# Norm products over 64 columns, and a quantised layer rounded on turned rows in two halves

## What was changed

In the delta layer each norm product moves 64 columns of the constants: two runs of 32, each of which ends in one of the two wanted ones; the results fill one PSUM bank, of which DVE reads every 32nd column. In the quantised layer the rows are scaled and rounded in turned form (rows on partitions, where the scale is one value per partition), then turned back; everything is cut in two halves of two batches; ACT scales the weights, multiplies and shifts them by the rounding constant, and subtracts it again; the row of scales goes to DRAM and comes back broadcast to all partitions; the maxima of the first weight are taken inside the leading norm's block; the last four tiles of the residual add move from POOL to DVE.

Removed lines of the quantised layer (they stand in the listing above), declarations of semaphores and blank lines are left out as "...":

```diff
--- before.py
+++ after.py
@@ -25,6 +25,7 @@
 STEPS_OF_TURN = 4 * (TAPS - 2) + 13 + 2 + 1
 LN_EPS, RMS_EPS, L2_EPS = 1e-5, 1e-6, 1e-6
 KEEP_BUSY = 4
+SS_OF_TILE = 64
 KEEP_FIRST = (4 * P, 2 * P)
 PROJECT_AT = (1, 2, 4)
@@ -100,7 +101,7 @@
         return self.const[:, at:at + n]
-def layer_norm(k, load=None, clear=()):
+def layer_norm(k, load=None, clear=(), then=None):
     nc, ln, n = k.nc, k.ln, k.norms
@@ -129,6 +130,8 @@
             for t in range(NT):
                 dve.tensor_scalar(k.x_res[:, t, :], k.x_res[:, t, :], mv[:, t, 0:1], rstd[:, t:t + 1],
                                   ALU.subtract, ALU.mult).then_inc(ln["normed"], 1)
+            if then is not None:
+                then(dve)
         @block.gpsimd
         def _(pool):
@@ -458,9 +461,10 @@
                 pe.wait_ge(sq_added, t + 1)
                 pe.wait_ge(raw_done, t * 4 + 3)
                 assert C_LT == C_UT + P
-                middle = k.const[:, C_UT + P // 2 - 1:C_LT + P // 2:P]
+                middle = k.const[:, C_UT + P // 2 - SS_OF_TILE // 2:C_UT + P // 2 - SS_OF_TILE // 2 + 2 * P]\
+                    .rearrange("p (w n) -> p w n", w=2)[:, :, 0:SS_OF_TILE // 2]
                 for tile in range(NT):
-                    done = pe.matmul(ps[:, 0, 2 * tile:2 * tile + 2], sq[:, tile, :], middle, start=True, stop=True)
+                    done = pe.matmul(ps[:, 0, SS_OF_TILE * tile:SS_OF_TILE * (tile + 1)], sq[:, tile, :], middle, start=True, stop=True)
                 done.then_inc(ss_ready, 1)
             def project_z(t, *tiles, peeled=False):
@@ -1012,7 +1016,8 @@
                 dve.wait_ge(cur_ready, t + 1)
                 dve.wait_ge(ss_ready, t + 1)
-                dve.tensor_scalar(ss[:].rearrange("p t w -> p (t w)"), ps[:, 0, 0:2 * NT], L2_EPS, None, ALU.add)\
+                dve.tensor_scalar(ss[:].rearrange("p t w -> p (t w)"), ps[:, 0, SS_OF_TILE // 2 - 1:NT * SS_OF_TILE:SS_OF_TILE // 2],
+                                  L2_EPS, None, ALU.add)\
                     .then_inc(sse_ready, 1)
                 dve.wait_ge(sse_ready, t + 1)
                 dve.tensor_scalar(eps_q[q][:], ss[:, :, 1], RMS_EPS * P, None, ALU.mult)
@@ -1255,144 +1260,245 @@
     nc, ps = k.nc, k.ps
     EPS, QMAX = 1e-6, 127.0
     ROUND = 1.5 * 2.0 ** 23
+    TAIL, HT, HB = 4, NT // 2, B // 2
     k.ctxT = k.sb("ctxT", [P, B, S])
     with ExitStack() as own:
         sb = lambda n, s, dt=F32: k.sb(n, s, dt, own)
         vs, ws = sb("q_vs", [P, KT, B, S]), sb("q_ws", [P, KT, B, S])
+        vr, wr = sb("q_vr", [P, NT * KT * P]), sb("q_wr", [P, NT * KT * P])
         vq, wq = sb("q_vq", [P, KT, B, S], BF16), sb("q_wq", [P, KT, B, S], BF16)
         wT = sb("q_wT", [P, KT, B, S])
         amax, ratio, root, s, rs = (sb("q_" + n, [P, 2, KT * B]) for n in ("amax", "ratio", "root", "s", "rs"))
         top, sc, rsc = (sb("q_" + n, [P, 2, NT]) for n in ("top", "sc", "rsc"))
...
+        shift = sb("q_shift", [P, 2])
+        rows = [sb(f"q_row{n}", [P, P * NT]) for n in range(2)]
+        row = [sb(f"q_row_by_tile{n}", [P, NT, P]) for n in range(2)]
         gate, up, sg, a = (sb("q_" + n, [P, B, S]) for n in ("gate", "up", "sg", "a"))
         mix = sb("q_mix", [P, NT, D])
...
+        V = [k.xT[:].rearrange("p c (b s) -> p c b s", b=B), a[:].unsqueeze(1)]
+        W = [wT[:], k.ctxT[:].unsqueeze(1)]
         KTS = [KT, 1]
+        scales_dram = nc.dram_tensor("q_scales", [2, P, NT], F32, kind="Internal").ap()
         def load_first(sp):
             sp.dma_start(wT[:], k.dram["fsideT"]).then_inc(w_loaded, 16)
             sp.dma_start(k.ctxT[:], k.dram["ctxT"]).then_inc(k.ctx_loaded, 16)
...
+        def weight_maxima(dve):
+            dve.wait_ge(w_loaded, 16)
+            dve.tensor_reduce(amax[:, 1, 0:KT * B], wT[:].rearrange("p c b s -> p (c b) s"), AX.X, ALU.max, apply_absolute_value=True)
+            dve.memset(shift[:, 0:1], ROUND)
+            dve.memset(shift[:, 1:2], -ROUND)
+        layer_norm(k, load_first, clear=k.delta_sems, then=weight_maxima)
         block = own.enter_context(nc.Block())
+        def half_of(q, h, kt):
+            return ps[:, 4 * q + h * kt:4 * q + (h + 1) * kt, :].rearrange("p a n -> p (a n)")
+        def by_row(ap, kt):
+            return ap.rearrange("p (t n) -> p t n", n=kt * P)
+        def by_chunk(ap, kt):
+            return ap.rearrange("p (c n) -> p c n", c=kt)
+        def own_half(ap, h, kt):
+            return ap[:, h * HT * kt * P:(h + 1) * HT * kt * P]
+        def product_at(lin, b, q):
+            if lin == 0:
+                return ps[:, 2 * (b // HB) + q, (b % HB) * S:(b % HB + 1) * S]
+            return ps[:, 2 + 4 * (b // HB) + b % HB, q * D:(q + 1) * D]
+        @block.sync
+        def _(sp):
+            for lin in range(2):
+                sp.wait_ge(sc_ready, lin + 1)
+                sp.dma_start(scales_dram[lin], sc[:, lin, :]).then_inc(row_stored, 16)
+                sp.wait_ge(row_stored, 16 * lin + 16)
+                sp.dma_start(rows[lin][:], scales_dram[lin].rearrange("p t -> (p t)").partition_broadcast(P)).then_inc(row_loaded, 16)
         @block.vector
         def _(dve):
             steps = k.steps
...
             dve.wait_ge(k.ctx_loaded, 16)
...
             for lin in range(2):
                 kt = KTS[lin]
                 n = kt * B
...
+                flat_v = V[lin].rearrange("p c b s -> p (c b) s")
+                steps.done(dve, dve.tensor_reduce(amax[:, 0, 0:n], flat_v, AX.X, ALU.max, apply_absolute_value=True))
                 steps.done(dve, dve.tensor_scalar(amax[:, :, 0:n], amax[:, :, 0:n], EPS, None, ALU.max))
                 steps.done(dve, dve.reciprocal(ratio[:, 1, 0:n], amax[:, 1, 0:n]))
                 dve.tensor_tensor(ratio[:, 0, 0:n], amax[:, 0, 0:n], ratio[:, 1, 0:n], ALU.mult).then_inc(ratio_ready, 1)
                 dve.wait_ge(root_ready, lin + 1)
...
+                dve.tensor_scalar(s[:, 0, 0:n], root[:, 0, 0:n], EPS, None, ALU.max).then_inc(s_ready, 1)
+                dve.wait_ge(s_ready, lin + 1)
                 steps.done(dve, dve.reciprocal(rs[:, 0, 0:n], s[:, 0, 0:n]))
...
+                factor = rs[:, 0, 0:n].rearrange("p (c b) -> p c b", b=B)
+                for h in range(2):
+                    own_b = slice(h * HB, (h + 1) * HB)
+                    dve.tensor_tensor(vs[:, 0:kt, own_b, :], V[lin][:, :, own_b, :],
+                                      factor[:, :, own_b].unsqueeze(3).to_broadcast([P, kt, HB, S]), ALU.mult).then_inc(v_scaled, 1)
+                for q, sem in enumerate((v_turned, w_turned)):
+                    for h in range(2):
+                        dve.wait_ge(sem, 2 * lin + h + 1)
+                        ins = dve.tensor_reduce(top[:, q, h * HT:(h + 1) * HT], by_row(half_of(q, h, kt), kt), AX.X, ALU.max,
+                                                apply_absolute_value=True)
                 steps.done(dve, ins)
...
+                dve.tensor_scalar(sc[:], top[:], EPS, 1.0 / QMAX, ALU.max, ALU.mult).then_inc(sc_ready, 1)
+                dve.wait_ge(sc_ready, lin + 1)
+                dve.reciprocal(rsc[:], sc[:]).then_inc(rsc_ready, 1)
+                dve.wait_ge(rsc_ready, lin + 1)
+                def limit_w(h):
+                    dve.wait_ge(w_shifted, 2 * lin + h + 1)
+                    dve.tensor_scalar(own_half(wr, h, kt), own_half(wr, h, kt), ROUND + QMAX, ROUND - QMAX, ALU.min, ALU.max)\
+                        .then_inc(w_limited, 1)
+                def quantise_v(h):
+                    dve.wait_ge(v_back, 2 * lin + h + 1)
+                    dve.tensor_scalar(vq[:, 0:kt, h * HB:(h + 1) * HB, :].rearrange("p c b s -> p c (b s)"),
+                                      by_chunk(half_of(0, h, kt), kt), ROUND - QMAX, ROUND, ALU.max, ALU.subtract)\
+                        .then_inc(v_quantised, 1)
+                for h in range(2):
+                    steps.done(dve, dve.tensor_tensor(by_row(own_half(vr, h, kt), kt), by_row(half_of(0, h, kt), kt),
+                                                      rsc[:, 0, h * HT:(h + 1) * HT].unsqueeze(2).to_broadcast([P, HT, kt * P]),
+                                                      ALU.mult))
+                    dve.tensor_scalar(own_half(vr, h, kt), own_half(vr, h, kt), ROUND, ROUND + QMAX, ALU.add, ALU.min)\
+                        .then_inc(v_limited, 1)
+                limit_w(0)
+                quantise_v(0)
+                limit_w(1)
+                quantise_v(1)
                 if lin == 0:
...
+                    dve.tensor_reduce(amax[:, 1, 0:KTS[1] * B], k.ctxT[:], AX.X, ALU.max, apply_absolute_value=True)
+                dve.wait_ge(row_copied, lin + 1)
+                pair = lambda ap: ap.rearrange("p (t n) -> p t n", t=2)
                 if lin == 0:
...
+                    for h in range(2):
+                        dve.wait_ge(product, h + 1)
+                        for q, dst in enumerate((gate, up)):
+                            for b in range(h * HB, (h + 1) * HB):
```

(172 more changed lines are left out.)

## The program it belongs to

```python
def _l2norm(x, eps=1e-06):
    return x * jax.lax.rsqrt((x * x).sum(-1, keepdims=True) + eps)
...
query = _l2norm(query)
key = _l2norm(key)
```

```python
def _smooth_quant_linear(x, w):
    # x: [T, D] activations, w: [O, D] weights
    amax_x = jnp.max(jnp.abs(x), axis=0)
    amax_w = jnp.max(jnp.abs(w), axis=0)
    s = jnp.sqrt(jnp.maximum(amax_x, EPS) / jnp.maximum(amax_w, EPS))
    s = jnp.maximum(s, EPS)
    xs = x / s
    ws = w * s
    x_scale = jnp.maximum(jnp.max(jnp.abs(xs), axis=-1, keepdims=True), EPS) / QMAX
    w_scale = jnp.maximum(jnp.max(jnp.abs(ws), axis=-1, keepdims=True), EPS) / QMAX
    x_q = jnp.clip(jnp.round(xs / x_scale), -QMAX, QMAX)
    w_q = jnp.clip(jnp.round(ws / w_scale), -QMAX, QMAX)
    return x_q @ w_q.T * x_scale * w_scale.T

def _expert_forward(xe, guw, dw):
    h = _smooth_quant_linear(xe, guw)
    gate, up = jnp.split(h, 2, axis=-1)
    a = jax.nn.silu(gate) * up
    return _smooth_quant_linear(a, dw)

x = _layernorm(x + _L0_attn_ref(x, ...), axis=-1)
x = _layernorm(x + _L0_xattn_ref(x, fside_BxS2xS2_0, ctx_1024), axis=-1)
```

## Where the time went without the edit

| what | value |
|---|---|
| time, median of 3 runs (lowest to highest) | 1955.32 us (1932.37 to 1958.21) |
| time of the profiled execution / its span | 1946.61 us / 1944.8 us |
| mean granted TensorE clock | 0.946 |
| PE busy | 1785.4 us (92%) |
| DVE busy | 1257.4 us (65%) |
| ACT busy | 994.2 us (51%) |
| POOL busy | 132.6 us (7%) |

### One profiled run, no edit

The page is one execution under the profiler, slowest core; times in us unless marked ns, Lnnn a source line. Parts: engine busy times, 40 slices in busy tenths (PEclk is TensorE's granted clock), DMA queues, the critical chain, the costliest instruction groups (busy, mean ns, idle before and its releaser), DMA issues. The chain is left out here.

```text
span 1944.8 us, 29203 instructions
## 1 busy us (share of the span) xinstructions
PE 1785.4 (92%) x9780; PEld 1244.6 (64%) x9780; DVE 1257.4 (65%) x3261; ACT 994.2 (51%) x2293; POOL 132.6 (7%) x125
## 2 busy tenths in 40 slices
PE   6899999999999999999999765899999999999897
PEld 4577677667766766776676553555555566776654
DVE  5787788788878778877877658322223644454535
ACT  5676677677767667776766431211111344444411
POOL 1001001100101010010101000100000000000000
PEclk8998899999989889988988887899999999999999
DMA  2101110110111011111101100123322100000010
GB/s 89 33 15 27 38 21 25 34 39 17 30 33 40 12 29 40 18 27 35 39 6 23 23 33 0 56 66 94 94 84 70 30 25 28 14 22 5 20 41 30
DMA packets 135860, 68.19 MB, mean 35 GB/s; under 512 B 109744, under 2 KB 118448, under 8 KB 135472
## 3 DMA queue, kind: packets, MB, share of 16 engines
q1 hardware_dynamic: 135728, 66.45, 13.4%
HBM read 59.01 MB, written 7.41 MB: 34 GB/s over the span
## 5 line engine op out<-in xcount | busy, mean ns | idle before, releaser
L451 PE MATMUL ps<-xT,w_in 128*128 128x512 f32 x512 | 233.0, 604 | 13.3 <-DMA w_in<-in_w_in 7.1
L1485 PE MATMUL ps<-xT,m_w 128*128 128x512 f32 x400 | 180.0, 592 | 1.1 <-PEq L109 1.1
L451 PEld LDWEIGHTS ps<-xT,w_in 128*128 128x128 f32 x512 | 95.5, 193 | 119.2 <-issue 112.4
L1001 DVE SCALAR_TENSOR_TENSOR conv<-raw,conv_cur,conv 128x1020 f32<-128x1020 f32 (+2 forms) x96 | 122.3, 1275 | 43.8 <-ACT conv L759 41.5
L1522 ACT ACTIVATE m_sg<-ps 128x512 f32<-128x512 f32 x50 | 29.9, 597 | 219.3 <-PE ps L1485 219.3
L1565 DVE TENSOR_TENSOR m_mid<-ps,m_weight 128x512 f32<-128x512 f32 x44 | 30.4, 691 | 165.8 <-PE ps L1485 165.8
L1485 PEld LDWEIGHTS ps<-xT,m_w 128*128 128x128 f32 x400 | 75.8, 190 | 75.6 <-issue 73.1
L478 PE MATMUL ps<-w_z,xT 128*128 128x256 f32 x512 | 123.6, 379 | 0.0
L1001 DVE SCALAR_TENSOR_TENSOR vT<-raw,conv_cur,vT 128x1020 f32<-128x1020 f32 (+2 forms) x96 | 122.0, 1271 | 1.7
L638 PE MATMUL ps<-w_out,E 128*128 128x256 f32 x512 | 116.3, 381 | 0.0
L1038 DVE SCALAR_TENSOR_TENSOR Bm<-ps,c_neg,E 128x128 f32<-128x128 f32 x256 | 77.4, 343 | 51.9 <-PE ps L525 45.2
(11 more groups left out here) (295 smaller groups left out, 3847.5 us busy)
## 6 DMA issues: line engine op xcount, KB each, us to landing
m_w<-in_m_w SPq DMA_DIRECT2D x25, 384.0 KB, 3.3
w_in<-in_w_in SPq DMA_DIRECT2D x16, 512.0 KB, 4.0
m_weight<-m_comb_rows SPq DMA_DIRECT2D x20, 256.0 KB, 4.5
x_w<-in_x_w SPq DMA_DIRECT2D x8, 640.0 KB, 3.8
w_z<-in_w_in SPq DMA_DIRECT2D x16, 256.0 KB, 3.1
w_out<-in_w_out SPq DMA_DIRECT2D x16, 256.0 KB, 3.0
d_blocks_out<-blk_uu SPq DMA_DIRECT2D x16, 256.0 KB, 2.2
f_raw<-in_f_w SPq DMA_DIRECT2D x8, 384.0 KB, 3.2
```

The source lines that it names most:

```text
L451: done = pe.matmul(ps[:, 2 * (ct % 2) + h, :], w_in[:, c, ct * P:(ct + 1) * P], k.xT[:, c, h * 512:(h + 1) * 512], start=c == 0, stop=c == ...
L1001: ins = dve.scalar_tensor_tensor(to, src, conv_cur[:, w:w + 1], to, ALU.mult, ALU.add)
L1485: done = pe.matmul(ps[:, 4 + 2 * half + m, :], w_gu[q][:, m, c, :], k.xT[:, c, half * HALF:(half + 1) * HALF], start=c == 0, stop=c == KT - 1)
```

## Timing with the edit

New time over old: 0.9706, so faster.

| what | before | after |
|---|---|---|
| time, median (lowest to highest) | 1956.76 us (1932.37 to 1961.0), 4 runs | 1888.03 us (1886.97 to 1889.43), 4 runs |
| time of the profiled execution / span | 1946.61 / 1944.8 us | 1889.43 / 1887.6 us |
| mean granted TensorE clock | 0.946 | 0.973 |
| delta layer, from the start of the span to the next norm | 1149.7 us | 1106.5 us |
| quantised layer with its leading norm | 74.0 us | 56.3 us |

The two medians differ by 68.7 us, 3.5%. The ratio estimated from all these runs, which is not the quotient of the medians, is more cautious: 0.9706 with a 95% interval from 0.9656 to 0.9755, 2.9% faster. The three lower rows are differences of the times at which each norm block starts. In the profiled executions the delta layer gave 43.2 us, the quantised layer 17.8 us, and 3.7 us came back as a loss behind them: 57.2 us in all.

A forecast was written before the change was run, and what follows sets the result against it. TensorE was taken to bound the delta layer where the norm products act, VectorE the quantised layer; 1955 - 38 (clock falls) - 15 (quantised layer) = 1902 us, range 1880 to 1944.

The forecast's parts named there:

- 64 columns would cost nothing: Delta layer's norm burst: bound by weight loads, 1.95 us with 2 or 128 columns, so 64 should add no time.
- a fall costs 4.2 us: Delta layer, burst to next v product: 11.31 us when the granted clock falls, 7.15 us when not; 4.2 us lost.
- most falls, not all, would go: Delta layer: streaming 64 columns removes most clock falls behind norm bursts, 35 to 40 us of about 50 us.
- the strongest way to the other side: Delta layer: falls come from waits ahead of the burst and stay; 1940 us, within 2% (chance of within 2%: 0.36).
- about 15 us for the quantised layer: Quantised layer: halves, work moved to ScalarE and no diagonal products together save about 15 us.
- The first product: Quantised layer, start of the scaling to the end of this product: 29.0 us should become about 21.
- the second linear: Quantised layer's later linear stage: expected to save 5 to 7 us.
- the gating: Quantised layer: gating and silu done in halves, expected to save 1 to 2 us.
- the maxima moved into the norm: Quantised layer: taking the maxima inside the norm, expected to save 1 us.
- one serial chain: Quantised layer before the change: VectorE bounds it, on a single serial chain from 1157.67 to 1223.7.
- the scales through DRAM: Quantised layer: the scale row's store and load take about 5 us, mostly hidden.

## Review

### Why the prediction was right, and where its sizes were off

The change took the median from 1956.76 to 1888.03 us, and the main cause is the granted clock of TensorE in the delta layer. The prediction took 53 us off the kernel's time, 38 of them by the clock and 15 in the quantised layer; measured were 68.7 us between the medians and 57.2 us between the two profiled executions. The norm products of a turn are a burst of 16 instructions. With 2 columns in each the clock falls from 2.4 to 1.2 GHz (1.0 to 0.5 in the records) behind 10 of the 15 bursts that lie in the turns, and stays low for 7 to 14 us; with 64 columns it falls behind none. With the wide products alone the kernel took 1905.45 us and showed no fall, against 1952.71 us for the kernel before beside it: 47.3 us. With the new quantised layer alone it took 1933.99 us, 18.7 us less, and showed 13 falls.

The prediction said that 64 columns would cost nothing because the burst is bound by its weight loads, not by the columns. Right, nearly: 16 instructions took 1.95 us with 2 columns, 1.96 us with 16 and 2.00 us with 64, 0.05 us a turn.

It said that a fall costs 4.2 us, from one turn with a fall beside one without. Right: the delta layer of the profiled kernel before, with ten falls, took 43.2 us longer than that of the kernel after, with none: 4.3 us for each.

It said that most falls, not all, would go, 35 to 40 of some 50 us. This is the term that was mis-sized, and the step that held the forecast back: all went, and with the wide products alone the medians differ by 47.3 us. With 16 columns an instruction 8 falls were left. The columns could have told more. In a run with the narrow burst and one product of 512 columns put ahead of it as a filler, 1024 columns (two instructions of 512) took 0.97 us from the start of the filler to the next start; 16 instructions of 64 columns move as many, so by that estimate the array streams through about half of the 2 us of the wide burst, and through almost none of the narrow one. That 16 instructions of 128 columns took the same 1.95 us as 16 of 2 said as much ahead of the runs.

It named as the strongest way to the other side that the falls come from the waits ahead of the burst, and would stay. That is refuted by the wide products alone, which leave those waits where they were. Timeline of PE in the six microseconds ahead of a burst, in brackets the idle time before each group; first the kernel before, ahead of a burst with a fall, then with the wide products alone, ahead of a burst without one:

```profile
224.33 0.69 PE L549 MATMUL ps<-UT,rhs 128*64 128x64 f32 x16 [0.50 <-DVE UT L1139]
226.35 0.69 PE L549 MATMUL ps<-UT,rhs 128*64 128x64 f32 x16 [0.28 <-DVE UT L1139]
228.83 0.69 PE L581 MATMUL ps<-U,Xs 128*64 128x64 f32 x16 [0.55 <-DVE Xs L1098]
```

```profile
219.76 0.69 PE L551 MATMUL ps<-UT,rhs 128*64 128x64 f32 x16 [0.81 <-DVE UT L1141]
221.78 0.69 PE L551 MATMUL ps<-UT,rhs 128*64 128x64 f32 x16 [0.28 <-DVE UT L1141]
224.26 0.69 PE L583 MATMUL ps<-U,Xs 128*64 128x64 f32 x16 [0.55 <-DVE Xs L1100]
```

The waits are no shorter, and the falls are gone. Nor do these waits decide between the turns: ahead of the burst at 298 us of the kernel before, which has no fall, they are 0.49, 0.28 and 0.55 us. The narrow burst alone does not decide it either, as it is in every turn of the kernel before and 5 of 15 have no fall, and with the filler ahead of it 4 falls were left. What decides, burst by burst, the runs don't show.

The number of falls seems to change from run to run of one kernel too: over 13 runs of the kernel before the times went from 1939.73 us at a mean granted clock of 0.951 to 1968.21 us at 0.935, and over four of the kernel after only from 1886.97 us at 0.976 to 1889.43 us at 0.973. The falls themselves were counted in one execution of each.

The Trainium skill ("TensorE: Matmul & The Clock Gate", What's actually happening) says that "the default state is throttled, and activity releases the throttle", by how busy the array has been of late. The runs agree with activity as the cause, 10 falls against none with nothing changed but the columns that move and the read of their results; yet the busy time of the records is not that activity: in the window from 230 to 240 us of the kernel before PE is busy for 10.00 of 10.00 us at a clock of 0.54.

It said about 15 us for the quantised layer, the low end of its own terms, which add up to 15 to 18 us. The layer took 56.3 us instead of 74.0, 17.8 less. The first product was mis-sized, 28.9 to 18.9 us where 29 to 21 was forecast; the second linear, 5.9 us, the gating, 0.9 us, and the maxima moved into the norm, 1.0 us, came out as forecast or just under. It called the layer bound by VectorE on one serial chain. In the stretch up to the first product VectorE was busy for 23.4 of 28.9 us before and for 16.7 of 18.9 us after, so 6.7 of the 10.0 us are work that VectorE no longer does and 3.3 us are waits that went. It said that the scales through DRAM would take 5 us, mostly hidden. They took 5.2 us, and their copy in the second linear holds VectorE up by another 1.7 us. How the gain divides between the halves, the work on ScalarE and the vanished diagonal products was not tried.

It did not see that 3.7 us would be lost behind the quantised layer. The loss goes with a fall of the granted clock behind the router products of the next layer: 32 instructions of 16 columns, another narrow burst. Timeline of PE of the kernel after, then windows of 3 us (stretch, length, busy times, granted clock third from the end):

```profile
1175.37 4.29 PE L1617 MATMUL ps<-m_gw,xT 128*128 128x16 f32 x32
```

```profile
1175.00:1178.00 3.00, 3.00 (x27) 2.76 (x25) 0.00 (x0) 0.75 (x1) 0.00 (x0) 1.00 0.00 0
1178.00:1181.00 3.00, 3.00 (x12) 2.31 (x12) 1.28 (x4) 0.64 (x2) 0.00 (x0) 0.53 0.00 0
1181.00:1184.00 3.00, 3.00 (x5) 1.11 (x4) 0.59 (x3) 1.54 (x2) 0.00 (x0) 0.50 0.00 0
1184.00:1187.00 3.00, 3.00 (x10) 1.88 (x9) 1.00 (x6) 0.00 (x0) 0.00 (x0) 0.83 0.00 0
```

The same products in the profile of the kernel before, with no fall behind them:

```profile
1235.65 3.64 PE L1511 MATMUL ps<-m_gw,xT 128*128 128x16 f32 x32
```

```profile
1238.00:1241.00 3.00, 3.00 (x17) 2.04 (x17) 1.57 (x5) 1.00 (x2) 0.00 (x0) 1.00 0.00 0
1241.00:1244.00 3.00, 3.00 (x12) 1.89 (x11) 1.37 (x8) 1.19 (x2) 0.00 (x0) 1.00 0.00 0
```

Over six profiled kernels the two go together: with a fall behind the router products the layers from there on took 724.8, 725.0 and 724.8 us, without one 721.1, 721.2 and 720.8 us. Of the four kernels with the new quantised layer three had that fall, of the two with the old one none; whether the new layer makes it likelier is open with so few, and whether the narrow products cause it too, as widening them was not tried.

### What to carry to other kernels

The profile calls PE busy throughout a burst of products with few moving columns, each with its own full weight load, but that says little about what streams through the array. Where the granted clock falls behind such a burst, move more columns of the moving operand than are wanted and read only the ones wanted. Here that cost 0.05 us a burst, as the burst stayed bound by its weight loads, and took all falls away, while a filler product ahead of the burst cost 1.4 us a turn and left four. Look for it where two turns of the same program differ in length, and where the times of one kernel spread together with its mean granted clock.

When a kernel's times spread, count in the profiled run the events that may make the spread, compare the turns with and without one, and price a change by their number. Subtract that price from the time of the profiled run itself, not from the median, as the median run may hold more such events.

### What the runs showed of the hardware

The granted clock can fall while the records call PE busy without a gap: in a turn of the kernel with the new quantised layer alone it fell inside the burst, which began at 293.98 us at full clock, and the 1.0 was back at 306 us, 12 us later, with PE busy all along. Over the falls counted in the four kernels that have any, the clock goes down 1 to 4 us behind the start of the burst, not at a fixed distance.

The number of moving columns in one burst acts by degrees: 10 and 13 falls of 15 with 2 columns, 8 with 16, none with 64 (in two kernels), though the burst lasts 1.95 to 2.00 us in all of them.
